# Reordering projections, queries, key rotation and feature transposes around the last head group of each batch

## What was changed

No arithmetic is added or removed; calls change places in the lists of all engines. In the last group the projections 0 to 2 of the group before move from between the scores of head 1 to behind the group's third query. In the two middle groups the fourth projection moves from the end of the fourth head to its front, with the load of `wvo` that follows it, and in the groups before the last the query `h0 + 5` moves from the front of that head to behind its `turn(3, 3)`. The next batch's key rotation takes its place in the last head, ahead of the query rotation, which goes wholly behind the group; GpSimd finishes the rotations early instead of after each residual. In the last group the four `feature` calls and the latent products are spread out. Shown for TensorE, the DMA queue and GpSimd; ScalarE's and VectorE's lists follow TensorE's.

```diff
@@ TensorE, last group, head 0
                     score(1, 0)
                     score(1, 1)
-                    project(0)
                     turn(0, 2)
                     score(1, 2)
                     turn(0, 3)
                     score(1, 3)
+                    query(h0 + 2)
+                    project(0)
                     project(1)
-                    query(h0 + 2)
                     project(2)
                 context(n, 0)
@@ TensorE, heads 1 and 2
                 if last and more:
                     pe.wait_ge(ln_xn, pl.at("xn"))
                     feature(0)
+                query(h0 + 3)
+                if last and more:
                     feature(1)
-                query(h0 + 3)
                 context(n, 1)
                 if last and more:
                     feature(2)
+                turn(2, 0)
+                turn(2, 1)
+                if last and more:
                     feature(3)
                     tell("feature", n)
-                turn(2, 0)
-                turn(2, 1)
                 score(3, 0)
                 score(3, 1)
+                turn(2, 2)
+                score(3, 2)
                 if last and more:
                     latent(0)
-                turn(2, 2)
-                score(3, 2)
                 turn(2, 3)
                 score(3, 3)
@@ TensorE, head 3
                 turn(3, 0)
                 turn(3, 1)
                 if not last:
-                    query(h0 + 5)
+                    if not first:
+                        project(3)
                     turn(3, 2)
                     score(0, 0)
                     score(0, 1)
                     turn(3, 3)
+                    query(h0 + 5)
                     score(0, 2)
                     score(0, 3)
-                    if not first:
-                        project(3)
                 else:
+                    if more:
+                        latent(3)
+                    turn(3, 2)
                     if more:
                         latent(2)
-                    turn(3, 2)
-                    if more:
-                        latent(3)
                     turn(3, 3)
                     if more:
-                        spin(n + 1, QQ, 0, new=True)
+                        spin(n + 1, KK, 0, new=True)
+                        spin(n + 1, KK, 1)
                 context(n, 3)
@@ TensorE, behind the last group
                 if more:
+                    spin(n0 + NG, QQ, 0, new=True)
                     spin(n0 + NG, QQ, 1)
-                    spin(n0 + NG, KK, 0, new=True)
-                    spin(n0 + NG, KK, 1)
@@ DMA queue, group
                     after_query(h0 + 4)
+                    if not first:
+                        after_project(n - 1)
                     after_query(h0 + 5)
                     pack(h0 + 6)
-                    if not first:
-                        after_project(n - 1)
@@ GpSimd, behind the last group
                 if more:
+                    spin_sum(n0 + NG, KK)
+                    spin_lo(n0 + NG, KK, 0)
+                    spin_lo(n0 + NG, KK, 1)
                     spin_sum(n0 + NG, QQ)
-                    spin_sum(n0 + NG, KK)
                 for t in range(NT):
                     residual(t, pl.at("batch") * 32 + (48 if more else 32))
+                    if more and t == 0:
+                        spin_lo(n0 + NG, QQ, 0)
+                        spin_lo(n0 + NG, QQ, 1)
                     if t >= 1:
                         rstd_of(t - 1, 1)
                         pl.done("residual")
-                    if more:
-                        spin_lo(n0 + NG, (QQ, QQ, KK, KK)[t], t % 2)
```

More of the change, by code:

```diff
@@ L603, in group @@
                     turn(3, 3)
+                    query(h0 + 5)
                     score(0, 2)
                     score(0, 3)
-                    if not first:
-                        project(3)
                 else:
                     if more:
-                        latent(2)
+                        latent(3)
                     turn(3, 2)
                     if more:
-                        latent(3)
+                        latent(2)
                     turn(3, 3)
                     if more:
-                        spin(n + 1, QQ, 0, new=True)
+                        spin(n + 1, KK, 0, new=True)
+                        spin(n + 1, KK, 1)
                 context(n, 3)
@@ L692, in build @@
         for n in range(NG * B):
-            for i, kind in enumerate((KK, QQ) if n % NG or n == 0 else (QQ, KK)):
+            for i, kind in enumerate((KK, QQ)):
                 told["unit", kind, n] = 4 * n + 2 * i + 2
@@ L991, in group @@
                     score(1, 1)
-                    pl.done("project")
                     turn(2)
@@ L996, in group @@
                     score(1, 3)
-                    pl.done("project")
                     query(h0 + 2)
-                    pl.done("project")
+                    pl.done("project", "project", "project")
                 context(n, 0)
@@ L1024, in group @@
                     feature(2, 0)
-                    feature(3, 0)
                 turn(0)
@@ L1031, in group @@
                     spun(n + 1, QQ)
+                elif more:
+                    feature(3, 0)
                 score(3, 0)
                 score(3, 1)
+                turn(2)
                 if last and more:
+                    score(3, 2)
                     latent(0)
-                turn(2)
-                turn(3)
-                score(3, 2)
+                    turn(3)
+                else:
+                    turn(3)
+                    score(3, 2)
                 score(3, 3)
@@ L1053, in group @@
                 if not last:
-                    query(h0 + 5)
+                    if not first:
+                        pl.done("project")
                     turn(2)
@@ L1058, in group @@
                     score(0, 1)
+                    query(h0 + 5)
                     score(0, 2)
                     score(0, 3)
-                    if not first:
-                        pl.done("project")
                 else:
                     if more:
-                        latent(2)
+                        latent(3)
                     turn(2)
                     if more:
-                        latent(3)
+                        latent(2)
                     turn(3)
                     if more:
-                        pl.done("spin")
+                        pl.done("spin", "spin")
                 context(n, 3)
@@ L1084, in batch @@
                 if more:
+                    spun(n0 + NG, KK)
                     spun(n0 + NG, QQ)
-                    spun(n0 + NG, KK)
-                    pl.done("spin", "spin", "spin", "kv_row", "kv_row", "shift")
+                    pl.done("spin", "spin", "kv_row", "kv_row", "shift")
                     query(NH * (b + 1))
@@ L1465, in group @@
                     turn(3)
+                    reciprocal(1, 2)
+                    score(1, 3)
                     if more:
@@ L1468, in group @@
                         row_vars(row_stats(3))
-                    reciprocal(1, 2)
-                    score(1, 3)
-                    project(1)
                     reciprocal(1, 3)
+                    query(h0 + 2)
+                    project(0)
                     if more:
                         rows_normed()
-                    query(h0 + 2)
+                    project(1)
                     project(2)
@@ L1504, in group @@
                     feature(2)
-                    feature(3)
                 turn(0)
                 turn(1)
+                if last and more:
+                    feature(3)
                 score(3, 0)
@@ L1512, in group @@
                 reciprocal(3, 0)
+                turn(2)
+                reciprocal(3, 1)
+                score(3, 2)
                 if last and more:
-                    reciprocal(3, 1)
                     latent(0)
[L1516 to L1520, removed]
                 turn(3)
@@ L1544, in group @@
                     reciprocal(0, 0)
+                    query(h0 + 5)
+                    reciprocal(0, 1)
                     score(0, 2)
-                    reciprocal(0, 1)
                     score(0, 3)
                     reciprocal(0, 2)
-                    if not first:
-                        project(3)
                     reciprocal(0, 3)
@@ L1553, in group @@
                     if more:
-                        latent(2)
+                        latent(3)
                     turn(2)
                     if more:
-                        latent(3)
+                        latent(2)
                     turn(3)
                     if more:
-                        spin(n + 1, QQ, 0)
+                        spin(n + 1, KK, 0)
+                        spin(n + 1, KK, 1)
                 context(n, 3)
@@ L1572, in batch @@
                 if more:
+                    spin(n0 + NG, QQ, 0)
```

(2 more changed lines are left out.)

## What the kernel has to compute

```python
h = layernorm(x) * (1 + ca) + sa
kv_c = h @ W_kvd + b_kvd                      # 512 x 128
q_c  = h @ W_qd + b_qd                        # 512 x 384
keys_r    = rope(heads(kv_c @ W_kr + b_kr))   # 64 per head
queries_r = rope(heads(q_c @ W_qr + b_qr))
q = concat([heads(q_c @ W_qu + b_qu), queries_r])
k = concat([heads(kv_c @ W_ku + b_ku), keys_r])
probs = softmax(causal(q @ k.T * scale))
ctx = probs @ heads(kv_c @ W_vu + b_vu)
x = x + ga * (ctx @ W_o + b_o)
h = layernorm(x) * (1 + cb) + sb
x = x + gb * (h @ base_w.T + base_b + 2.0 * lora_out(h, top-2 gate))
```

## Where the time went without the edit

| what | value |
|---|---|
| time, median of 3 runs | 2280.82 us (2278.77 to 2281.82) |
| the profiled execution: its own time, span of its trace | 2280.99 us, 2279.2 us |
| TensorE matmuls busy | 2070.8 us, 91% of the span |
| VectorE, ScalarE, GpSimd busy | 61%, 37%, 37% |
| mean granted clock of TensorE | 0.955 of full speed |
| the chain that ended last, by engine | PE 68%, DVE 10%, DMA 7%, ACT 7%, POOL 6% |
| `wvo` loads | 32 of 2048 KB, median 10.4 us from issue to landing |

### One profiled run, no edit

How to read it: one execution, slowest core, us unless ns; L and a number is a source line. 1 busy time by engine, 2 the same in 40 slices (tenths; PEclk the granted TensorE clock), 3 DMA queues, 4 the chain that set the end, 5 groups by cost and what they waited for, 6 DMA issues and landing times.

```text
span 2279.2 us, 31352 instructions
## 1 busy us (share of the span) xinstructions
PE 2070.8 (91%) x10860; PEld 1720.1 (75%) x10860; DVE 1395.0 (61%) x4057; ACT 853.0 (37%) x2155; POOL 835.6 (37%) x909
## 2 busy tenths in 40 slices
PE   5768989899899998999898998999898998999977
PEld 2247878788778887788787887788787887778866
DVE  4335656676565665666566765656656765656643
ACT  2224433254333443244332543334432443334431
POOL 2013431454244441444333541444314542435312
PEclk8888999999999999999999999999999999999998
DMA  8956553565436553555435564465625654365531
GB/s 331 369 176 154 144 138 105 155 183 141 126 132 186 133 151 124 162 163 155 126 122 160 155 156 144 140 164 133 167 88 161 180 147 121 133 184 139 149 113 71
DMA packets 115749, 352.20 MB, mean 155 GB/s; under 512 B 14066, under 2 KB 14226, under 8 KB 113544
## 3 DMA queue, kind: packets, MB, share of 16 engines
q1 hardware_dynamic: 112440, 339.08, 51.9%
q0 software_dynamic: 3152, 11.10, 1.3%
HBM read 220.03 MB, written 29.43 MB: 109 GB/s over the span
## 4 chain that ended last, share of the span: by engine, by line
PE 68%; DVE 10%; DMA 7%; ACT 7%; POOL 6%; issue 2%; SPq 1%; POOLq 0%; DVEq 0%; ACTq 0%
PE mb L309 14%; PE mb L311 14%; PE mb L310 14%; PE mb L416 5%; PE sk L309 5%; PE sk L311 4%; PE sk L310 4%; DMA wvo<-wvo_d 4%; PE sk L404 3%; PE sk L405 3%; DMA acc<-in_wmod 2%; ACT pr L904 2%; DVE pT L1201 2%; POOL rr L1645 2%; POOL acc L1664 2%
## 5 line engine op out<-in xcount | busy, mean ns | idle before, releaser
L1650 POOL TENSOR_TENSOR pr<-pr,rsm 128x128 f32<-128x128 f32 (+3 forms) x512 | 371.2, 726 | 1007.4 <-DVE rsm L1195 1003.5
L904 ACT ACTIVATE pr<-sk,nb 128x128 f32<-128x128 f32 (+3 forms) x512 | 270.9, 529 | 514.3 <-DVE nb L1187 513.7
L1201 DVE TENSOR_TENSOR pT<-mb,pT 128x128 fp32r<-128x128 f32 (+3 forms) x512 | 237.4, 484 | 91.8 <-ACT pT L911 91.1
L1184 DVE CUSTOM_DVE_ANT_0 sk<-sk,cst 128x128 f32<-128x128 f32 (+3 forms) x512 | 249.2, 487 | 31.7 <-PE sk L405 31.7
L911 ACT ACTIVATE pT<-mb 128x128 fp32r<-128x128 f32 (+3 forms) x512 | 204.9, 435 | 124.1 <-PE mb L416 116.9
L309 PE MATMUL sk<-kvT,qa 128*128 128x128 f32 (+3 forms) x512 | 198.6, 388 | 47.7 <-issue 22.0
L416 PE MATMUL mb<-cst,pr 128*128 128x128 f32 x1280 | 205.3, 276 | 5.2 <-DVE cxT L1128 2.6
L1130 DVE SCALAR_TENSOR_TENSOR qa<-mb,qbias,qa 128x512 fp32r<-128x512 f32 x128 | 96.0, 750 | 146.8 <-ACT qa L866 146.8
L1645 POOL TENSOR_TENSOR rr<-rr 128x512 fp32r<-128x512 f32 x128 | 167.1, 1322 | 23.5 <-ACT rr L899 23.5
L416 PEld LDWEIGHTS mb<-cst,pr 128*128 128x128 f32 x1280 | 152.3, 141 | 29.3 <-DVE cxT L1128 4.2
L311 PE MATMUL sk<-kvT,qa 128*128 128x128 f32 (+3 forms) x512 | 170.4, 333 | 0.0
(11 more groups left out here) (213 smaller groups left out, 4987.2 us busy)
## 6 DMA issues: line engine op xcount, KB each, us to landing
wvo<-wvo_d SPq DMA_DIRECT2D x32, 2048.0 KB, 10.4
kk<-rr SPq DMA_DIRECT2D x256, 256.0 KB, 4.6
wp<-wp_d SPq DMA_DIRECT2D x129, 384.0 KB, 4.4
q<-rr SPq DMA_DIRECT2D x256, 128.0 KB, 3.6
wr<-wr_d SPq DMA_DIRECT2D x33, 768.0 KB, 5.0
xn<-in_x SPq DMA_DIRECT2D x16, 1024.0 KB, 9.0
pT<-base_d SPq DMA_DIRECT2D x8, 2048.0 KB, 8.1
rr<-in_heads_w SPq DMA_DIRECT2D x16, 576.5 KB, 8.6
```

The source lines that it names most:

```text
L904: nc.scalar.activation(pr[:, j % 2, o:o + w], sk[i][:, 0:w], ACT.Exp, bias=nb[:, j % 2, i:i + 1], scale=-1.0, accum_out=sm[:, j % 2, i:i + ...
L1184: nc.vector.tensor_tensor_reduce(ps, ps, maskt[:, S - w:S], -SCALE, 3.0e38, ALU.add, ALU.min, nmx[:, j % 2, i:i + 1]).then_inc(s_min, 1)
L1201: nc.vector.tensor_tensor(pTv[:, LO, at[0], at[1]], mb[pl.slot("m")][:, 0:w].rearrange("p (k n) -> p k n", n=P), pTv[:, HI, at[0], at[1]], ...
L1650: nc.gpsimd.tensor_tensor(pr[:, j % 2, o:o + w], pr[:, j % 2, o:o + w], rsm[:, j % 2, i:i + 1].broadcast_to([P, w]), ALU.mult).then_inc(p_ ...
```

## On the chip

The kernel now needs 4.3% less time.

The kernel after takes 2181.05 us (median of 4 runs, 2176.08 to 2188.45) against 2279.8 us before in the same comparison: a ratio of 0.957 with a 95% interval of 0.9541 to 0.96. The prediction was 2182 us.

What follows compares the result with a forecast made beforehand. The prediction took TensorE to bound the kernel and summed 76 us (weights' wait) + 28 (first score) - 10 (lost cover) + 5 (features) = 99 us, giving 2182 us, range 2158 to 2216.

Steps and rivals of the forecast that it cites:

- The wait for the weights: Last group of each batch, first projection waiting for its load: 58 us of waits plus 18 of slow stepping, about 76 us.
- 3 us to spare: Last group's first projection: load about 6 us earlier, projection about 5 later, together 11 us against waits of at most 7.9.
- a fixed landing time: Load of the projection weights: takes 10.35 us, so starting about 6 us earlier it lands that much earlier.
- The half-rate matmuls: Eleven matmuls behind the weights' load step at 0.43 us instead of 0.23, about 2.2 us more per batch; should vanish.
- The first score's wait: Next batch's first score, waiting for the packed rotation: finished about 8 us earlier, worth perhaps 38 us, counted as 28.
- the give-back: Experts behind the rotation gain: they wait about 1.5 us per batch for their features, cutting 38 us to 28.
- Lost cover: 16 middle groups' next-head softmax loses 2.8 us of projection as cover, first groups lose a query: 10 us charged.
- the way to the other side: All 24 non-last groups: TensorE waits at turns and contexts, 4 us each, packed-rotation gain given back: 2300 us; slower 0.04.
- Features one by one: Spreading the features: a gain of perhaps 5 us.

## Review

### Why the prediction was right, and where its terms were off

The main cause of the gain is the time at which one 2 MB load of projection weights is issued. Each batch's last group waited 7.3 us on TensorE for it, and 2.2 us were lost behind each wait to matmuls at half rate. The change issues the load about 6 us earlier in the work and no longer right behind a packing (four small DMAs that bring a head's rotated queries and keys into place), and the stretch that held the wait lost 79.0 us over the 8 batches. With the whole change in place and only that one DMA issue put back behind the next packing, the kernel took 2262.3 instead of 2181.1 us and the stretch grew by 79.3 us. The second cause, 36.4 us, is the next batch's rotation, which the first score of that batch no longer waits for; with the rotation part alone the tail of the batches fell by 32.3 us.

**The wait for the weights: forecast 76 us, measured 79.0.** Right in cause and size. The prediction set two moves together, the load earlier by 6 us and the first projection later by 5, against a wait of up to 7.9 us that neither covers by itself, and counted on 3 us to spare. That step was wrong: in the kernel after, the load lands 6.2 us before it is needed. With the earlier load alone the stretch already lost 75.3 us; with the later projection alone it lost 19.0.

**The step that failed under it: a fixed landing time.** The forecast took the load's 10.35 us as its length wherever it stood. It lands sooner when no packing is queued ahead of it: with the earlier load alone it landed after 7.9 us, and 9.55 us from issue to use left no wait. It lands later when more packing is issued during it: with the later projection alone after 12.8 us, since the scores that now ran during the load set off the next head's four packing DMAs. Half of the 4.8 us that this move won went there. The Trainium skill, "DMA: Bandwidth & Descriptors", section "Issuing engines are not separate DMA queues", says that DMAs started from ScalarE, SyncE or GpSimd run on the same 16 DMA engines and interleave. The traces agree, with the same 2 MB landing after 7.9, 10.35 or 12.8 us by what was in flight with it.

**The half-rate matmuls: forecast 2.2 us behind each wait, and they went with it.** Where a wait of 4.95 us stayed, the granted clock of the next 5.2 us was 0.50, the lower of TensorE's two levels (1.2 GHz); in the kernel after, where TensorE goes straight on, the matmuls step at 0.23 us. The Trainium skill, "TensorE: Matmul & The Clock Gate", section "HAM oscillation — how this bites in real kernels", describes waits for DMA that throttle the clock again, so that each burst of matmuls starts cold. The traces agree for the weights: behind each of their waits, 4.3 to 8.3 us in the six kernels that had them, the clock fell to 0.50 and the step was 0.43 us. Behind the shorter wait of the first score it was not always so; the last section has the rows.

**The first score's wait: forecast 28 us, measured 36.4.** The cause was right: the score waited for the last rotation step, which GpSimd did behind the fourth residual, and that step now ends 8.5 us earlier in the work, where about 8 was forecast. The mis-sized term is the give-back: 1.5 us per batch of waiting for features in the experts' matmuls was charged (10 us), and such a wait came in the last batch alone, 1.7 us against 1.0 before. What did grow is the wait at the transpose of the shift, from 3.8 to 6.7 us over the span. The forecast also read the score's wait in six batches, 22.0 us, where it stood in seven, 25.8 us. What the forecast did not see is why both halves of the edit are needed. With only GpSimd's four rotation steps put behind the first residual the kernel took 2274.8 us, because 5.97 us of rotation in a row delayed the second residual, VectorE with it, and TensorE waited 3.9 us at the transpose of the shift instead. With only the rotation's place on TensorE changed it took 2273.2 us, because the last rotation step stayed behind the fourth residual and the score went on waiting, 17.9 us in six batches. The change starts the key rotation earlier, so that two of the four steps are done before the residuals begin.

**Lost cover: forecast 10 us, measured 5.9, in one of the two places named.** The charge was for 16 middle groups whose softmax loses a projection as cover, and for the first groups, which lose a query. The middle groups lost 0.0 us, so the way to the other side that the forecast named, 4 us of waiting in every group but the last, did not come either. The first groups, which lost the query ahead of their fourth head's turn, pay it all: a new wait of about 1 us at a score in each of the 8 batches, which the trace puts down to the eviction of the transposed probabilities, and in one batch a half-rate stretch of 1.5 us. The size is not firm: with the same TensorE lists and only the load's issue put back, the same heads lost 11.0 us, with such a stretch in four batches.

**Features one by one: forecast a gain of 5 us, measured none.** The second head of the last group, where one of the four was moved, changed by 0.2 us; the third, where another and the first latent product were moved, grew by 8.5 us, in half-rate stretches of four batches, and the fourth by 1.8.

So both causes were right, but that the sum, -99 us, was met by -99.4 is luck, for errors cancel: 3 and 8 us too little gain in the two places and 4 too much charge, against 15 us in the last group's later heads that were forecast as a gain of 5 and came as a loss of 10.

What stays open: the last group's later heads with the features alone put back were not run, so whether the spreading favours the half-rate stretches is not settled. They do not need it: with only GpSimd's order changed, and TensorE's list as before, the third head had one in six batches and took 7.7 us more; the kernel before had one in one batch, the kernel after in five, and with the kernel after's lists but the load's issue put back there were three.

### What to carry to other kernels

A wait for a single-buffered load is priced from issue to need, and the first question is what stands ahead of the load in its queue and what the engines will issue while it runs: here moving one issue ahead of five others was worth 81 us, and pushing the need back by 4.8 us gained half of that because the work in between set off rival transfers. When a serial engine holds up a consumer, putting its step first only moves the wait unless the step's own inputs also come earlier; look at who stands behind it in the same list. Count a stall of a few microseconds on TensorE at its length plus the half-rate stretch that the trace shows behind it, and do not count on that stretch to the microsecond: a place that an edit did not touch showed a shorter one here.

### What the runs showed of the hardware

What a wait costs behind it in half-rate matmuls is not fixed. At the next batch's first score TensorE waited 3.6 to 3.8 us in seven batches, in the kernel before and in the one with only the first projections put back. In the first the granted clock over the 5 us behind the wait was 0.50 in all seven batches, in the second 0.66 in all seven, and this is the 8.1 us that the tails of the second gained. One batch of each (the clock is the number ahead of the last two):

```profile
947.70:952.70 5.00, 5.00 (x20) 4.97 (x21) 2.23 (x9) 1.70 (x4) 0.00 (x0) 0.50 0.87 225
935.10:940.10 5.00, 5.00 (x24) 4.71 (x25) 2.96 (x13) 2.29 (x7) 0.40 (x1) 0.66 0.91 257
```

With only the rotation's place on TensorE changed, the score waited 2.8 to 3.3 us in six batches, and in three of them the clock stayed at 1.00, in the other three it was 0.66. One of the three, the score and the 5 us from it on:

```profile
948.21 0.30 PE L309 MATMUL sk<-kvT,qa 128*128 128x128 f32 x1 [3.13 <-DVE hT L1128]
...
948.20:953.20 5.00, 5.00 (x37) 4.78 (x37) 3.58 (x14) 2.27 (x7) 0.40 (x1) 1.00 0.88 225
```

Nor does the half-rate clock follow from the work of a stretch alone. The third head of the last group ran in the kernel after with the same three short waits in two batches; TensorE's timeline of one batch, then of a later one:

```profile
606.72 0.66 PE L317 MATMUL mb<-cst,xn 128*128 128x128 f32 x4 [0.52 <-DVE hT L1133]
608.57 0.44 PE L416 MATMUL mb<-cst,pr 128*128 128x128 f32 x2 [0.86 <-DVE hT L1133]
609.17 0.66 PE L317 MATMUL mb<-cst,xn 128*128 128x128 f32 x4 [0.16 <-DVE cxT L1133]
```

```profile
1855.50 0.66 PE L317 MATMUL mb<-cst,xn 128*128 128x128 f32 x4 [0.52 <-DVE hT L1133]
1857.35 0.44 PE L416 MATMUL mb<-cst,pr 128*128 128x128 f32 x2 [0.86 <-DVE hT L1133]
1857.94 1.11 PE L317 MATMUL mb<-cst,xn 128*128 128x128 f32 x4 [0.16 <-DVE cxT L1133]
```

And the granted clock in the two microseconds behind, in the same two batches:

```profile
610.20:612.20 2.00, 2.00 (x16) 2.00 (x15) 1.50 (x6) 1.03 (x2) 0.00 (x0) 1.00 0.45 93
```

```profile
1859.00:1861.00 2.00, 2.00 (x12) 2.00 (x11) 1.07 (x4) 1.35 (x2) 0.00 (x0) 0.50 0.31 51
```

In the first batch the clock stayed at 1.00, in the second it fell to 0.50, and the head took 15.0 and 18.1 us. What decides it is not shown by these rows; it is worth up to 3 us a batch, and it is most of the 8.5 us that the third head lost.
